# Order of weight casts, row subtractions and gathers in a mixture of experts, and where its weighted rows are added

### Which function is being tuned?

```python
scores = xf @ gate_w + gate_b
scores = scores.at[:, :K_SHARED].set(NEG_INF)
probs = softmax(scores)
topv, topi = top_k(probs, 3)
combine = combine.at[arange(T)[:, None], topi].add(topv)
combine = combine.at[:, :K_SHARED].add(1.0)
h = einsum('td,edh->eth', xf, fc1_w) + fc1_b[:, None, :]      # 768 -> 1536
h = gelu(h, approximate=False)
h = (h - mu) * rsqrt(var + LN_EPS) * ln_w[:, None, :] + ln_b[:, None, :]
y = einsum('eth,ehd->etd', h, fc2_w) + fc2_b[:, None, :]      # 1536 -> 768
out = einsum('te,etd->td', combine, y)
# x = x + out
```

### What does the change do?

ScalarE casts the early chunks before it copies the turned hidden rows, and both ScalarE and VectorE prepare the next tile's rows before the late chunks. All slot numbers are read once, a column per tile, into an on-chip table; GpSimd takes a tile's column with a copy and issues the next gather at the start of its step. The rows that results are added to are stored in the output itself, behind the first weights in the queue; the adds go there with a bounds check that drops unused slots, and the closing copy goes.

```diff
-                for lo, hi in APART:
-                    sp.dma_start(total_rows[0:N, :].rearrange("(t p) d -> p t d", p=P)[lo:hi],
-                                 x_rows[lo:hi]).then_inc(total_out, 16)
-                sp.dma_start(total_rows[N:N + S, :].rearrange("(p r) d -> p r d", r=2),
-                             x_rows[0:S // 2, 0:2, :]).then_inc(total_out, 16)
                 for c in EARLY:
                     sp.dma_start(w1_in_rows[:, c, :], fc1_w[0, c * 128:(c + 1) * 128, :]).then_inc(w1_in[c], 16)
+                for lo, hi in APART:
+                    sp.dma_start(out.rearrange("(t p) d -> p t d", p=P)[lo:hi], x_rows[lo:hi]).then_inc(total_out, 16)
...
                 sp.wait_ge(merged_out, 16)
+                with nc.allow_non_contiguous_dma(reason="a column per tile"):
+                    sp.dma_start(tokens[:], slot_token[SHARED * S:, :].rearrange("(j s) o -> s j o", s=S)[:, :, 0:1]
+                                 ).then_inc(tokens_in, 16)
...
-                    nc.gpsimd.dma_start(slot_idx[:], slot_token[bass.ds(j * S, S), :]).then_inc(idx_in, 16)
-                    pool.wait_ge(idx_in, 16 * (j - SHARED + 1))
+                    nc.gpsimd.tensor_copy(slot_idx[:], tokens[:, bass.ds(j - SHARED, 1), :]
+                                          .rearrange("s o i -> s (o i)")).then_inc(idx_ok, 1)
+                    pool.wait_ge(idx_ok, j - SHARED + 1)
...
-                    nc.gpsimd.indirect_dma_start(total_rows, bass.IndirectOffsetOnAxis(ap=out_idx[:, 0:1], axis=0),
-                                                 y[:], None, compute_op=ALU.add).then_inc(y_out, 16)
+                    nc.gpsimd.indirect_dma_start(out, bass.IndirectOffsetOnAxis(ap=out_idx[:, 0:1], axis=0),
+                                                 y[:], None, bounds_check=N - 1, oob_is_err=False,
+                                                 compute_op=ALU.add).then_inc(y_out, 16)
...
                 def tile(j, before, again, add=True):
+                    if not isinstance(j, int):
+                        gather(j + 1, True)
                     spread_row(j, 0, again)
...
-                    if not isinstance(j, int) or j + 1 >= SHARED:
-                        gather(j + 1, not isinstance(j, int))
+                    if isinstance(j, int) and j + 1 == SHARED:
+                        gather(j + 1, False)
...
                 def step(j, again):
-                    copy_hidden(j - 1, again)
                     if not isinstance(j, int):
                         g, g_next = group_of(act, j), group_of(act, j + 1)
                         with act.If(g_next - g == 1):
                             first_parts(g_next, EARLY, j + 1)
+                        copy_hidden(j - 1, again)
                         hidden(j)
+                        copy_tokens(j + 1)
                         with act.If(g_next - g == 1):
                             first_parts(g_next, LATE, j + 1)
...
                         with dve.If(g_next - g == 1):
                             second_parts(g_next, EARLY, j + 1)
                         hidden(j, True)
+                        token_parts(j + 1, True)
                         with dve.If(g_next - g == 1):
                             second_parts(g_next, LATE, j + 1)
...
-    with stage(nc) as (last_stage, sem):
-        written = sem("written")
-        with nc.Block() as block:
-            @block.sync
-            def _(sp):
-                sp.dma_start(out.rearrange("n d -> (n d)").rearrange("(p e) -> p e", p=128),
-                             total_rows[0:N, :].rearrange("n d -> (n d)").rearrange("(p e) -> p e", p=128)).then_inc(written, 16)
-                sp.wait_ge(written, 16)
```

More of the change, by code:

```diff
@@ L103, in gnn_moe @@
         ones = sb("ones", [P, 128])
-        total_rows = dram("total_rows", (N + S, D))
         gnn = ExitStack()
@@ L109, in gnn_moe @@
         with moe:
-            mixture(nc, a, out, moe, sb, dram, bank, x_space, x_rows, ident, eps, before, ones, total_rows)
+            mixture(nc, a, out, moe, sb, dram, bank, x_space, x_rows, ident, eps, before, ones)
 def row_stats(nc, chain, src, width, stats, mv):
@@ L1134, in graph_layers, with mixture @@
         kept.close()
-def mixture(nc, a, out, moe, sb, dram, bank, x_space, x_rows, ident, eps, before, ones, total_rows):
+def mixture(nc, a, out, moe, sb, dram, bank, x_space, x_rows, ident, eps, before, ones):
     def mb(name, shape, dt=F32):
@@ L1194, in mixture @@
         xfT = x_space[:, 0:KD * N].rearrange("p (k n) -> p k n", k=KD)
-        slot_idx = fb("slot_idx", [S, 2], I32)
+        slot_idx = fb("slot_idx", [S, 1], I32)
+        tokens = fb("tokens", [S, NTAB - SHARED, 1], I32)
         out_idx = fb("out_idx", [S, 2], I32)
@@ L1232, in mixture @@
         first_f = fb("first_f", [NTAB, S])
-        row_is_shared = fb("row_is_shared", [NTAB, S])
+        row_is_shared = y[0:NTAB, 4 * S:5 * S]
         shared_i = fb("shared_i", [SHARED, S, 2], I32)
@@ L1248, in mixture @@
         row_in = [sem(f"row_in{u}") for u in range(2)]
-        idx_in, xg_in, y_out, go = (sem(s) for s in ("idx_in", "xg_in", "y_out", "e_go"))
+        tokens_in, idx_ok, xg_in, y_out, go = (sem(s) for s in ("tokens_in", "idx_ok", "xg_in", "y_out", "e_go"))
         out_idx_in, y_ok = sem("out_idx_in"), sem("y_ok")
@@ L1323, in _ @@
                 sp.wait_ge(merged_out, 16)
+                with nc.allow_non_contiguous_dma(reason="a column per tile"):
+                    sp.dma_start(tokens[:], slot_token[SHARED * S:, :].rearrange("(j s) o -> s j o", s=S)[:, :, 0:1]
+                                 ).then_inc(tokens_in, 16)
                 sp.wait_ge(choice_set, 16 * TOP)
                 sp.wait_ge(shared_out, 16)
-                sp.wait_ge(total_out, 48)
+                sp.wait_ge(total_out, 32)
                 sp.wait_ge(token_out, 48)
@@ L1369, in gather @@
                         pool.wait_ge(x_turned, j - SHARED)
-                    nc.gpsimd.sem_inc(go, 1)
-                    nc.gpsimd.dma_start(slot_idx[:], slot_token[bass.ds(j * S, S), :]).then_inc(idx_in, 16)
-                    pool.wait_ge(idx_in, 16 * (j - SHARED + 1))
+                    nc.gpsimd.tensor_copy(slot_idx[:], tokens[:, bass.ds(j - SHARED, 1), :]
+                                          .rearrange("s o i -> s (o i)")).then_inc(idx_ok, 1)
+                    pool.wait_ge(idx_ok, j - SHARED + 1)
                     nc.gpsimd.sem_inc(go, 1)
@@ L1404, in tile @@
                         pool.wait_ge(tables_ok, 1)
-                        pool.wait_ge(merged_out, 16)
+                        pool.wait_ge(tokens_in, 16)
                         pool.wait_ge(token_out, 48)
                     load_row(j + 1, 0, j + 1, True)
-                    if not isinstance(j, int) or j + 1 >= SHARED:
-                        gather(j + 1, not isinstance(j, int))
+                    if isinstance(j, int) and j + 1 == SHARED:
+                        gather(j + 1, False)
                     spread_row(j, 3, again)
@@ L1631, in step @@
                         first_parts(1, EARLY, j + 1)
+                        copy_hidden(j - 1, again)
                         hidden(j)
+                        copy_tokens(j + 1)
                         first_parts(1, LATE, j + 1)
                     else:
+                        copy_hidden(j - 1, again)
                         hidden(j)
-                    copy_tokens(j + 1)
+                        copy_tokens(j + 1)
                     load_out_slots(j - 1, again)
@@ L1642, in _ @@
                 act.wait_ge(xf_ok, T)
-                act.wait_ge(total_out, 48)
+                act.wait_ge(total_out, 32)
                 for n in range(2 * T):
@@ L1875, in step @@
                         hidden(j, True)
-                    if isinstance(j, int) and j + 2 == SHARED:
-                        merge()
-                    token_parts(j + 1, True)
+                        if j + 2 == SHARED:
+                            merge()
+                        token_parts(j + 1, True)
                     output(j - 1, again)
```

### What does the profiler show before the change?

The page is one execution under the profiler, slowest core; times in us unless marked ns, Lnnn a source line. Parts: engine busy times, 40 slices in busy tenths (PEclk is TensorE's granted clock), DMA queues, the critical chain, the costliest instruction groups (busy, mean ns, idle before and its releaser), DMA issues. The chain is left out here.

```text
span 2214.9 us, 35616 instructions
## 1 busy us (share of the span) xinstructions
PE 1819.6 (82%) x8050; PEld 1316.7 (59%) x8051; DVE 1345.2 (61%) x1791; ACT 833.4 (38%) x1837; POOL 875.1 (40%) x887
## 2 busy tenths in 40 slices
PE   0468979999657598999966399999999999998995
PEld 0335557777557456777743267666676665675663
DVE  7986768888779334555533783547334656447542
ACT  0551047777555213333312222425222534324331
POOL 3790026666501103655641245333343333434431
PEclk9999989999877799999987689999999999999998
DMA  9400032111071302211202521576615688646644
GB/s 299 114 0 4 1 79 47 40 40 45 27 181 46 122 0 49 39 38 43 38 19 63 176 84 18 160 262 205 194 31 177 202 289 303 216 153 236 230 159 141
DMA packets 101911, 253.13 MB, mean 114 GB/s; under 512 B 33203, under 2 KB 33961, under 8 KB 101076
## 3 DMA queue, kind: packets, MB, share of 16 engines
q1 hardware_dynamic: 60994, 202.40, 27.3%
q0 software_dynamic: 22144, 21.97, 5.2%
q10 hardware_dynamic: 18720, 28.09, 4.9%
HBM read 221.55 MB, written 32.75 MB: 115 GB/s over the span
## 5 line engine op out<-in xcount | busy, mean ns | idle before, releaser
L1503 PE MATMUL psum<-w,work 128*128 128x384 f32 x1344 | 453.4, 495 | 0.0
L771 POOL DMA_INDIRECT logit_tab<-logit,idx x352 | 339.3, 964 | 247.3 <-issue 115.8
L1503 PEld LDWEIGHTS psum<-w,work 128*128 128x128 f32 x1344 | 258.8, 194 | 173.0 <-issue 10.9
L806 PE MATMUL psum<-fs_hi,pick 125*128 x704 | 250.3, 355 | 56.8 <-ACT pick L852 28.5
L1181 DVE TENSOR_TENSOR w_lo<-w_in_rows,w_hi 128x1536 fp32r<-128x1536 f32 x96 | 175.5, 1880 | 177.5 <-ACT w_hi L1178 167.5
L806 PE MATMUL psum<-fd_hi,pick 125*128 x704 | 255.9, 363 | 0.0
L904 DVE SCALAR_TENSOR_TENSOR relu<-psum,attn_s 128x768 f32<-128x768 f32 x176 | 161.7, 955 | 139.5 <-PE psum L806 131.2
L1365 POOL PARTITION_BROADCAST all_rows<-row x112 | 201.6, 1800 | 113.2 <-DMA row<-in_L_ffn_ln_b 64.0
L806 PE MATMUL psum<-fd_lo,pick 125*128 x704 | 239.8, 341 | 0.0
L806 PE MATMUL psum<-fs_lo,pick 125*128 x704 | 239.5, 340 | 0.0
L806 PEld LDWEIGHTS psum<-fs_hi,pick 125*128 125x128 f32 x704 | 133.6, 190 | 111.6 <-issue 93.6
(11 more groups left out here) (318 smaller groups left out, 3016.5 us busy)
## 6 DMA issues: line engine op xcount, KB each, us to landing
w_in_rows<-in_L_ffn_fc_w SPq DMA_DIRECT2D x96, 768.0 KB, 6.5
w<-in_L_ffn_fc_w SPq DMA_DIRECT2D x96, 768.0 KB, 6.1
rows<-row_tab ACTq DMA_DIRECT2D x92, 256.0 KB
logit_tab<-absent SPq DMA_DIRECT2D x5, 2187.5 KB
pair<-logit_tab SPq DMA_DIRECT2D x5, 2187.5 KB
logit_tab<-logit,idx POOLq DMA_INDIRECT x352
weights<-in_L_gnn_W1s SPq DMA_DIRECT2D x1, 2304.0 KB
weights<-in_L_gnn_W1d SPq DMA_DIRECT2D x1, 2304.0 KB
```

The costliest lines, as they stand in the source:

```text
L771: nc.gpsimd.indirect_dma_start(logit_tab[k], bass.IndirectOffsetOnAxis(ap=idx[:, u:u + 1], axis=0), logit[:, u, :], None).then_inc(scatter ...
L806: last = nc.tensor.matmul(psum[0:EB, to + lo:to + hi], pick[:, i, v, side * EB:(side + 1) * EB], parts[side][half][:, bass.ds(tiles[2 * (i ...
L1503: last = nc.tensor.matmul(bank[3 + b][:, 0:HALF], hT[:, c, :], w2[:, c, b * HALF:(b + 1) * HALF], start=(c == 0), stop=(c == KF - 1))
```

### How long did it take before?

| | us |
|---|---|
| median of 3 runs | 2219.34 (2213.25 to 2223.84) |
| profiled execution, its own time | 2216.53 |
| its span in the profile | 2214.9 |
| TensorE matmuls busy | 1819.6 (82%) |
| VectorE busy | 1345.2 (61%) |
| ScalarE busy | 833.4 (38%) |
| GpSimd busy | 875.1 (40%) |

### What was expected?

The prediction took TensorE to set the pace where the change acts, with 62.4 us of waits in the routed loop. Gains of 25 + 15 + 11 + 1 = 52 us, less 5, gave 2219 − 47 = 2172 us, range 2153 to 2196.

### What happened to the run time?

Faster: a run takes 3.1% less time than it did.

The changed kernel takes 2149.41 us (median of 4 runs, 2146.89 to 2154.65), the one before 2218.36 us beside it (2213.25 to 2223.84). The ratio is 0.9691, 95% interval 0.9672 to 0.971: 69 us less, against 47 us forecast, and just under the lower end of the range, 2153 us. The profiled execution took 2147.21 us, its span is 2145.6 us.

What follows compares the result with a forecast made beforehand.

Steps and rivals of the forecast that it cites:

- 25 us for the gather: Routed loop: gathering first, with slots already on chip, moves the late-gather waits a whole step ahead, saving 25 us.
- 15 for the changes of expert: Routed loop, changes of expert: early casts and next rows before late chunks shorten the weight chain, saving 15 of about 34 us.
- 5 for transfers that collide: Taken off the summed gains of 52 us, for transfers that now collide: 5 us.
- six late gathers: Routed loop: six steps in the chain of waits, some 4.7 us over the floor each, together 28 us.
- the 1 forecast: Opening: the weights' earlier place in the opening queue gives 1 us or so.
- Transfers will keep half: Changes of expert: one-tile groups load about 9.4 MB in one step, so transfers keep half, leaving a 15 us gain.
- The strongest way to slower: ScalarE waits for an early chunk before copying hidden rows, TensorE stands: 14 changes, 5 us each, 70 us; about 2252 us.
- the 11 forecast: End: adding onto the output removes the closing copy and the barrier before it, 11 us in all.

### Why was the prediction wrong?

The forecast was faster, 2172 us with 2153 to 2196; the time is 2149.41 us. The direction and the places were right, the sizes were not.

**The main cause** of the 69 us is a pair: the gather at the head of GpSimd's step, and the next rows ahead of the late weight chunks, ScalarE's copies and VectorE's low parts alike. With these two alone, and nothing else of the change but its order at the one step from the shared expert, the kernel took 2147.46 us against 2218.7 beside it, and TensorE never stood in the loop from the first routed product to the last (658.1 us, against 723.3 before). Neither part alone came near this. With only the gather moved the kernel took 2248.47 us, 28.6 slower, and the loop 755.0: the late gathers had hidden stands of TensorE for the next rows' low parts, which grew from 14.9 to 66.7 us. Some 20 us of that came from a broadcast on GpSimd that fell on the last subtraction; with the broadcast ahead of the gather the stands were 46.8 us and the kernel took 2215.7 us, still no faster than before. With only the reordering on ScalarE and VectorE, the early casts included, it took 2207.6 us, the loop 718.5, and ten late gathers stayed.

**The step that failed is the adding of separate terms** for the loop: 25 us for the gather and 15 for the changes of expert, read off as shares of the 62.4 us by which the loop exceeded its steps without waits, less 5 for transfers that collide. The waits were not separate. The forecast counted six late gathers by the chain of waits; TensorE in truth waited for nine, 23.9 us. In four of those nine steps it stood again for the low parts, and in the other five the late gather hid that wait altogether: with the gather moved, it stood for low parts in all nine. A chain shows only the wait that ended last, and removing one uncovered the other. By itself the gather's term came out at 31.7 us more in the loop, and the order's, with its early casts, at 4.8 less. That the sum, 40 - 5 = 35 us, came as near to the measured 45.8 as it did is luck.

Of the 22.3 us by which the profiled spans' difference, 69.3 us, exceeds the forecast, 10.8 lie in the loop, 7.1 between the mixture's beginning and it (8.1 us for the 1 forecast) and 1.5 at the end; 2.9 lie in the graph layers, which the change does not touch.

**"Transfers will keep half" was wrong.** With the hidden rows' copies put back ahead of the early casts, or with the pair alone, the loop runs at 657.9 and 658.1 us with no stand, at 224 and 228 GB/s: the weights came in time where ScalarE did not put their casts ahead of the copies, and the 5 us for colliding transfers did not come either. The kernel before said so already: in its loop ScalarE's casts waited for a transfer of first weights only 5.9 us in all, in nine waits. What kept something was the order on ScalarE, not the transfers' rate. The early chunks' casts stand ahead of the hidden rows' copies, and an early chunk is loaded behind the second weights; one landed 11.08 us after its issue. This made eight stands of TensorE, 14.3 us, and the loop 677.5 in place of 657.9 us: 19.6 us given back. With the copies put first again, and the rest of the change kept, the kernel took 2132.15 us.

**The strongest way to slower was real, but small.** It was that wait of ScalarE, priced at 14 changes with 5 us each, 70 us. It came at eight and cost 19.6 us.

**Clock.** The forecast priced steps from start to start, so it held the clock's part without seeing it. Of the loop's 45.8 us, 22.7 are less standing (37.0 to 14.3 us within the loop) and 23.1 are the same matmuls running faster (busy 686.27 to 663.20). In the run with only the gather moved, the granted clock was 0.50 after a 3.59 us stand, and a first product took 11.38 us, against 8.39 without a stand. The Trainium skill's page "TensorE: Matmul & The Clock Gate" (Part 1) names two states of the clock, 2.4 and 1.2 GHz, by how busy the engine has been; the 0.50 behind that stand and the 1.00 of a loop without stands agree.

**The end was about right, the opening was not.** Without the closing copy the span ends 7.6 us after the last add's issue in place of 20.1, 12.5 us for the 11 forecast. The weights' earlier place in the opening queue was put at 1 us; from the mixture's beginning to its first product it is 28.3 us against 33.9. The three casts that waited for transfers now run back to back as soon as ScalarE is free, and ScalarE's next copies begin 14.7 us after the mixture's beginning in place of 20.3. With only the sums kept in the output, the weights first in the queue and no closing copy, these 5.6 us came as well, and the kernel took 2196.14 us, 23.8 less than before.

What stays open: the rows' order on both engines without early casts and with the late gather was not run by itself, nor ScalarE's half of it without VectorE's, so how much of the 12.3 us of the reordering alone is its own is not split. The bounds check was not separated from the rest of the output's part.

### What carries over to other kernels?

When two waits can end in the same step, a chain of waits shows one of them; count each engine's waits by what they waited for, and ask of each repair which wait ends last once it is done. Judge such repairs as a set: here one alone made the kernel slower, and the pair brought as much as the whole change. And an engine that works in the order of its program should not do what waits for a transfer (the early casts) ahead of what another engine needs now (the hidden rows' copies).

### What did the runs show of the hardware?

A broadcast on GpSimd and a subtraction on VectorE got in each other's way: with only the gather moved, a 128x1536 subtraction with both inputs on chip took 3.21 us when a broadcast had begun 0.65 us before it, 1.755 in the median, and the broadcast took 2.39 us, 1.79 in the median. In that run's routed steps no subtraction without a broadcast beside it took longer than 1.76 us, and the kernel was 33 us faster once that broadcast went ahead of the gather. The price lies in what waits: in the changed kernel with the hidden rows' copies put back first, subtractions of 3.21 us stand in the trace over twenty times, and TensorE never stood for them. The Trainium skill's page "SBUF — State Buffer" (Who interferes with whom) says that a VectorE instruction with two SBUF inputs contends with a GpSimd instruction that reads SBUF; the trace agrees.

The read of all slot numbers in one strided column transfer landed in 3.9 us. One tile's slot load in the kernel before took 4.0 us in the median (1.9 to 9.8); the one transfer replaced those of 24 tiles.
